# Weighted sums in two halves of 256 queries, and score banks without a repeat at the wrap of the loop

**Profiler page.** One profiled execution on the slowest core, in us unless ns is written; L12 is line 12 of the kernel. 1 busy time (PEld: TensorE's weight loads), 2 busy tenths in 40 slices (PEclk: granted clock), 3 DMA queues, 4 the chain that ended last, 5 costly groups with the idle time before them and its releaser, 6 DMA issues. The chain is left out here.

```text
span 6223.0 us, 137268 instructions
## 1 busy us (share of the span) xinstructions
PE 5741.3 (92%) x36560; PEld 1767.1 (28%) x36560; DVE 5651.7 (91%) x6200; ACT 4708.3 (76%) x8950; POOL 1998.8 (32%) x3781
## 2 busy tenths in 40 slices
PE   8868999999999999999999999999999999987775
PEld 4541222222222222222222222222222222225423
DVE  7869999999999999999999999999999999966716
ACT  5655888888888888888888888888888888873304
POOL 7971222222222222222222222222222222225406
PEclk9988999999999999999999999999999999998878
DMA  5671222222222222222222222222222222206598
GB/s 179 202 207 35 49 48 48 50 47 48 48 50 50 50 50 50 50 49 49 49 49 49 48 47 47 49 50 50 50 50 50 50 48 50 49 9 199 191 340 276
DMA packets 436713, 491.05 MB, mean 79 GB/s; under 512 B 99283, under 2 KB 298099, under 8 KB 436195
## 3 DMA queue, kind: packets, MB, share of 16 engines
q1 hardware_dynamic: 435171, 483.57, 32.3%
q10 hardware_dynamic: 1024, 0.53, 0.0%
HBM read 360.60 MB, written 123.21 MB: 78 GB/s over the span
## 5 line engine op out<-in xcount | busy, mean ns | idle before, releaser
L682 DVE TENSOR_REDUCE at_largest<-at_ps_m 128x1 f32<-128x1024 f32 x4096 | 4782.8, 1212 | 98.7 <-PE at_ps_m L787 29.1
L668 ACT ACTIVATE at_e<-at_ps_e 128x512 f32<-128x512 f32 x8192 | 4232.0, 603 | 837.5 <-PE at_ps_e L760 837.4
L787 PE MATMUL at_ps_m<-k_stack,q_stack 48*128 48x512 bf16 x8192 | 2749.4, 386 | 119.8 <-DVE at_largest L682 87.6
L760 PE MATMUL at_ps_e<-q_stack,k_stack 51*128 51x512 bf16 x8192 | 2470.5, 382 | 77.7 <-ACT at_e L668 42.2
L775 PE MATMUL at_ps_o<-at_e,at_v 128*32 128x512 f32 x16384 | 2248.8, 620 | 1.1 <-issue 1.1
L760 PEld LDWEIGHTS at_ps_e<-q_stack,k_stack 51*128 51x128 bf16 x8192 | 622.2, 94 | 2472.1 <-ACT at_e L668 2248.3
L587 POOL TENSOR_TENSOR at_negated<-at_zeros,at_largest_t 128x32 f32<-128x32 f32 x256 | 64.3, 251 | 3405.8 <-DVE at_largest_t L689 3405.8
L787 PEld LDWEIGHTS at_ps_m<-k_stack,q_stack 48*128 48x128 bf16 x8192 | 617.5, 93 | 880.8 <-DVE at_largest L682 845.1
L775 PEld LDWEIGHTS at_ps_o<-at_e,at_v 128*32 128x32 f32 x16384 | 452.2, 149 | 502.5 <-issue 354.3
L630 POOL TENSOR_TENSOR at_rms<-at_mean_eps,at_minus_half 128x16 f32<-128x16 f32 x128 | 372.5, 2910 | 10.0
L436 PE MATMUL pr_ps_q<-pr_xn_t,pr_w 128*128 128x512 f32 x512 | 232.6, 597 | 2.5 <-issue 1.8
(11 more groups left out here) (130 smaller groups left out, 2806.3 us busy)
## 6 DMA issues: line engine op xcount, KB each, us to landing
k_stack<-k_parts SPq DMA_DIRECT2D x1536, 64.0 KB
q_stack<-q_parts SPq DMA_DIRECT2D x256, 192.0 KB
q_stack<-q_parts SPq DMA_DIRECT2D x256, 128.0 KB
w_first<-in_w SPq DMA_DIRECT2D x32, 1024.0 KB, 11.7
ex_w_second<-in_w SPq DMA_DIRECT2D x32, 1024.0 KB, 12.8
q_parts<-pr_parts SPq DMA_DIRECT2D x96, 256.0 KB, 2.5
k_parts<-pr_parts SPq DMA_DIRECT2D x96, 256.0 KB, 2.8
pr_x_in<-in_x SPq DMA_DIRECT2D x16, 1024.0 KB, 5.8
```

The source lines that it names most:

```text
L668: nc.scalar.activation(e[:, j % E_BUFS], ps_e[:, (HALVES * u + j) % SLOTS], ACT.Exp, scale=SCALE).then_inc(exp_done, 1)
L682: nc.vector.reduce_max(largest[:, u % 2, j // SIDE, j % SIDE:j % SIDE + 1], ps_m[:, j % 2], AX.X).then_inc(max_done, 1)
L760: nc.tensor.matmul(ps_e[:, (HALVES * u + j) % SLOTS], k_stack[rows, u, pair, c, kt * P:(kt + 1) * P], q_stack[rows, u, pair, c, half * HAL ...
L787: last = nc.tensor.matmul(ps_m[:, j % 2, half * HALF:(half + 1) * HALF], q_stack[rows, u, pair, c, t * P:(t + 1) * P], k_stack[rows, u, pa ...
```

**Timings so far.**

| what | us |
|---|---|
| time, median of 3 runs (lowest, highest) | 6217.02 (6216.34, 6227.95) |
| the profiled execution's own time | 6225.11 |
| its span in the profile | 6223.0 |
| busy over the span: PE / DVE / ACT | 5741.3 / 5651.7 / 4708.3 |
| busy from 2300 to 3300 us (inside the attention loop): PE / DVE / ACT | 969.35 / 982.30 / 835.89 |
| all exponentials (L668 x8192) / all maxima (L682 x4096) | 4232.0 / 4782.8 |
| all weighted sums (L775 x16384 records, two for each matmul) | 2248.8 |
| one turn of the loop, four quads (3049.77 to 3208.03) | 158.26 |

**Reference program.**

```python
scores = jnp.einsum('bhqd,bhkd->bhqk', q, k)              # 32 maps of 1024 x 1024 per batch
probs = jax.nn.softmax(scores.astype(jnp.float32), axis=-1)
probs = probs.reshape(b, H, 2, s, s)
w = probs[:, :, 0] - lam * probs[:, :, 1]
attn = jnp.einsum('bhqk,bhkd->bhqd', w, v)
```

**Patch.** The four weighted sums of a group are no longer issued as one block ahead of the group's third score. The columns 0 to 255 of all four are issued ahead of its first score, and the columns 256 to 511 ahead of its third. The first group of each half of a quad is still done in one block ahead of the third score, since it has to wait for the transpose that reads the bank. Score banks went by the running number modulo 3; a turn has 256 scores, so the last of one turn and the first of the next shared bank 0. Now the last two of a turn take banks 0 and 2, and the waits are counted from the last use of the bank. The place that the loop head of TensorE's instructions gets moves from 80 to 200.

```diff
-        PE_HEAD, ACT_HEAD, DVE_HEAD = 80, 160, 176
+        PE_HEAD, ACT_HEAD, DVE_HEAD = 200, 160, 176
...
+            def bank(u, j):
+
+                at = HALVES * u + j
+                return {BUFS * HALVES - 2: 0, BUFS * HALVES - 1: 2}.get(at, at % SLOTS)
+
+            def scores_since(u, j):
+
+                return {0: 2, 1: 4, BUFS * HALVES - 2: 2, BUFS * HALVES - 1: 4}.get(HALVES * u + j, SLOTS)
...
-                            nc.scalar.activation(e[:, j % E_BUFS], ps_e[:, (HALVES * u + j) % SLOTS], ACT.Exp,
+                            nc.scalar.activation(e[:, j % E_BUFS], ps_e[:, bank(u, j)], ACT.Exp,
...
-                    behind = j + 1 - SLOTS
-                    if u == 0 and j < SLOTS:
-                        behind = (0, -2, -1)[j]
-                    pe.wait_ge(exp_done, HALVES * n + behind + SLOTS)
-                    nc.tensor.matmul(ps_e[:, (HALVES * u + j) % SLOTS],
+                    pe.wait_ge(exp_done, HALVES * n + j + 1 - scores_since(u, j) + SLOTS)
+                    nc.tensor.matmul(ps_e[:, bank(u, j)],
...
-                def weighted_sums(i, u, g):
+                def weighted_sums(i, u, g, columns):
...
-                    pe.wait_ge(exp_done, HALVES * n + QUAD * (g + 1) + SLOTS)
+                    if columns.start == 0:
+                        pe.wait_ge(exp_done, HALVES * n + QUAD * (g + 1) + SLOTS)
                     for tile in range(QUAD):
                         last = nc.tensor.matmul(
-                            ps_o[32 * tile:32 * tile + 32, :], v[:, u, tile // 2, kt::TILES],
-                            e[:, (QUAD * g + tile) % E_BUFS],
-                            start=(kt == 0), stop=(kt == TILES - 1), tile_position=(0, 32 * tile))
-                    last.then_inc(sums_done, 1)
+                            ps_o[32 * tile:32 * tile + 32, columns], v[:, u, tile // 2, kt::TILES],
+                            e[:, (QUAD * g + tile) % E_BUFS, columns],
+                            start=(kt == 0), stop=(kt == TILES - 1 and columns.stop == HALF), tile_position=(0, 32 * tile))
+                    if columns.stop == HALF:
+                        last.then_inc(sums_done, 1)
...
                     for x in range(QUAD):
-                        if x == 2:
+                        done = (g - LAG) % GROUPS
+
+                        columns = {(0, False): slice(0, HALF // 2), (2, False): slice(HALF // 2, HALF),
+                                   (2, True): slice(0, HALF)}.get((x, done % TILES == 0))
+                        if columns is not None:
                             if g >= LAG and this_quad:
-                                weighted_sums(i, u, g - LAG)
+                                weighted_sums(i, u, done, columns)
                             elif g < LAG and last_quad:
-                                weighted_sums(i - (u == 0), (u - 1) % BUFS, GROUPS - LAG + g)
+                                weighted_sums(i - (u == 0), (u - 1) % BUFS, done, columns)
```

**Predicted.** The prediction took a TensorE-ScalarE ring as the bound before and VectorE's own work after: a quad falls from 39.56 to 38.1 us, 1.46 x 128 = 187 us gained, giving 6030 us, range 5980 to 6120.

**After the run.** Run time went down by 2.4%.

The kernel after takes 6068.55 us (median of 4 runs, 6060.19 to 6080.44) against 6221.25 us (median of 4 runs, 6216.34 to 6227.95) for the kernel before. The ratio is 0.9755, 95% interval 0.9734 to 0.9776: 153 us less. The profiled execution has a span of 6062.2 us.

What follows compares the result with a forecast made beforehand.

Steps and rivals of the forecast that it cites:

- The pace is set by a ring: Attention loop, TensorE and ScalarE: score, exponential, score and block of weighted sums follow in series, 2.42 us per group.
- VectorE only looks full: Attention loop before: VectorE needs 2.24 us per pair of maxima, less than 2.42; merged rows hide its small gaps.
- A half block costs between 0.57 and 0.72 us of TensorE: Half of the weighted sums: 0.57 us if cost goes by columns alone, 0.72 if 0.3 us is paid twice.
- a part of 0.3 us that is paid for each block: Estimated part of the weighted-sum block's about 1.1 us on TensorE, paid twice when the block is halved.
- VectorE's own work is the bound: Attention loop after: 32 x 1.12 us plus about 1.9 for five transposes gives 37.7 us a quad.
- The allowance for the waits: VectorE and TensorE still wait for one another over two banks, so a quad takes 38.1 us, not 37.7.
- The stall at the wrap of the banks: 0.40 us and a smaller one behind it per turn, contained in a quad's 39.56 us; new banks remove it.
- The strongest way to a slower kernel: Starting costs make a half block hold TensorE 0.8 us: 2.46 us per group, 6270 us; chance of slower 0.06.

**Why the prediction was right, and where its sum was off.**

The prediction was 6030 us (5980 to 6120), 187 us faster, and 6068.55 us was measured, 153 us faster. The main cause of the gain is that the whole block of weighted sums no longer stands in one chain with a score and its exponential. That is shown from two sides: with the same half-width matmuls and the new banks, but both halves set back to the old place, the kernel took 6258 us and a group 2.43 us; with the kernel before left as it was and only the exponential cut from 512 to 384 columns, it took 6117 us against 6222. The halves with the banks of before brought 137 us, the new banks with whole blocks 12.

- *The pace is set by a ring: score 0.42, exponential 0.65, score to block 0.32, block 1.03, in sum 2.42 us a group; VectorE only looks full.* Right as to the ring, by the two runs above. But VectorE had little to spare: in the kernel before it waited 1.4 us in a quad of 39.6 (ahead of nine of 32 maxima, 0.10 to 0.15 us each, and at the wrap of the banks), and between these it worked at its own pace. So the shorter exponential, which took 0.10 us off a group, brought 105 us and not 0.10 x 16 x 128 = 205. The ring was not the only one either: with the exponential cut the group stopped at 2.32 us, on a second ring through both maxima of VectorE and the whole block. The prediction named only the first. The kernel after shows neither wait: its maxima start 1.13 us apart.
- *A half block costs between 0.57 and 0.72 us of TensorE.* It costs 0.70, near the upper end. The reason given for the upper end was an estimate, a part of 0.3 us that is paid for each block. The runs place it: two half blocks in a row take the same 1.03 us as the whole from start to next score, and only apart do they cost 2 x 0.70 against 1.13 us. So it is paid for each change between the two kinds of matmul, and not for the narrower instructions. The Trainium skill's page "TensorEngine Tiling (Array Packing)" says in its section "Key Properties" that changing the tiling mode drains the engine; the trace agrees in that such a change costs time, with 0.27 us for one more change there and back in a group.
- *Then VectorE's own work is the bound, 37.7 us a quad, 38.1 with the two engines' mutual waits.* Measured 37.90 us, with a maximum every 1.13 us in place of 1.18. The allowance for the waits was 0.2 us a quad too large, 26 us in all. TensorE's half group of 1.14 us is now level with VectorE's 1.13. That neither would gain alone is argued from this and not tested.
- *The stall at the wrap of the banks is contained in the 39.56 us of a quad before; new banks remove it.* With the banks alone the stall of 0.40 us went and one of 0.25 us stayed, and the kernel took 6210 us, 12 us less. With the halves neither is left, but a new and larger stall stands 20 us behind, where TensorE's loop jumps back: 1.7 us a turn on average, some 53 us in all. This term is missing in the prediction, which counted the new matmuls as time on the engine, but not as code. One turn of TensorE's loop has 1,476 matmul and 1,472 weight-load records now, 1,026 and 1,024 before. One turn of the kernel after and one of the kernel before, in the view by stretches:

```profile
2376.00:2528.00 152.00, 149.30 (x1476) 47.95 (x1472) 151.65 (x149) 136.39 (x257) 42.59 (x100) 1.00 0.25 52
```

```profile
2418.30:2576.56 158.26, 153.35 (x1026) 40.07 (x1024) 155.43 (x148) 132.25 (x257) 42.36 (x101) 1.00 0.27 49
```

(Length, busy us and records of PE, PEld, DVE, ACT and POOL, then granted clock, DMA share and GB/s.)

A turn took 158.27 us before, four quads of 37.90 are 151.6, and 153.3 were measured. Without that loss the groups and banks would have brought 6.7 x 31 = 208 us, more than the 187 forecast; with it, 5.0 x 31 = 154. The allowance that was too large and the stall that was left out have opposite signs, so a part of the closeness of 6030 to 6069 us is luck.

That the stall belongs to the jump and to the added code is shown. It stands at the jump back in every trace with 50,896 matmul records, wherever the halves or the banks are, and at no jump back in the traces with 36,560. With the loop head at 80 in place of 200 its rhythm changed (one stall of up to 7.7 us in four turns, hardly any between) at the same total time. With two turns for one jump there was none at the turn between. And every idle stretch of TensorE of more than 0.8 us in these loops ends 2.3 to 3.8 us after the start of a 16 KiB packet on the DMA queue named `instruction`, while such packets come 11 us apart on average. Why the packet starts late at some jumps, and why a jump over a body of two turns costs up to 11.5 us and raised the time to 6106 us, is not shown.

The Trainium skill's page "Runtime: NRT & Kernel Launch", section "Instruction fetch mechanics", says that a taken branch to code outside the window that is held forces a fetch before execution can go on, and gives 2048 instructions as what TensorE holds. The trace agrees as to the place of the stall and the packet ahead of its end. The traces do not show that the amount held decides: the kernel before jumps back over 2,050 matmul and weight-load records without such a stall, and yet 10 packets arrive in each of its turns, against 14 in the kernel after. The four more came with TensorE's added code; most likely the loop of before was fetched anew in each turn too, only in time.

The strongest way to a slower kernel, a half block of 0.8 us and more, did not come: 0.70 us. It was not far off, since at 0.8 us TensorE would have been back at the pace of before.

**What to carry to other kernels.**

An engine that is 98% busy in merged rows can still be paced by another: look for the ring of waits (bank, producer, consumer, and what stands between them in an in-order list), add its links, and compare the sum with the period; then ask what the next ring is, and how much the engine that looks full really waits (here 1.4 us in 39.6), before pricing the gain. A long block in an in-order list is worth cutting where it stands in series with another engine's latency, as long as the cut costs less than the slack of its engine. Count added instructions twice, as time and as code: in a loop whose body is large, more code can come back as idle time at the jump, and a body of two turns made it worse here (6106 us against 6069). Where TensorE idles and the profile names nothing that it waits for, look at the DMA queue named `instruction`.

**What the runs showed of the hardware that was not expected.**

- The stall does not always stand behind the last matmul of a turn. In the kernel after that matmul itself is late: its weights were loaded at 689.07 us and it started at 695.01, and the profile shows nothing that it waited for. It is just the one that VectorE needs next. With the loop head at 80 in place of 200 the last matmul of a turn ran on time (2367.90) and the first block of the next one was late (2374.82, behind 6.55 us of idle time); so it was with two turns for one jump.
- A long stall is paid again in the clock. After the idle time of 5.36 us that ended at 695 us, in the kernel after, the granted TensorE clock was 0.50 of full speed (1.2 of 2.4 GHz), and it was back at 1.00 within the next 8 us; in these groups stalls of 0.79 and 0.34 us follow. In this kernel the clock fell so behind each of the eight longest stalls at a jump back, and inside the loop at no other place. The rows give the mean of each stretch:

```profile
680.00:688.00 8.00, 7.74 (x86) 2.47 (x84) 8.00 (x9) 7.57 (x15) 2.70 (x2) 1.00 0.61 105
695.70:699.70 4.00, 4.00 (x26) 0.68 (x22) 3.07 (x4) 1.61 (x4) 0.00 (x0) 0.50 0.14 40
699.70:703.70 4.00, 4.00 (x36) 0.99 (x34) 3.66 (x4) 3.03 (x7) 0.00 (x0) 0.84 0.01 2
703.70:707.70 4.00, 4.00 (x48) 1.11 (x40) 4.00 (x4) 3.87 (x8) 0.00 (x0) 1.00 0.00 0
```

- The time may be less even with the stalls: the kernel after ranges over 20 us in four runs and the one with two turns for one jump over 47, the kernel before over 16 in 13 runs. Four runs are too few to show it.
